# Query stacks loaded in two halves, and one wide masked maximum for each head of a diagonal bank

## The diff under test

The two loads of a query stack (eight heads, 256 KB in each of six transfers) become loads of four heads each, with a semaphore for each unit, and the first maximum bank of a unit waits for its own four heads. The projections of q move one step forward, that of v's transposes goes behind them, and the splitting of the first q section moves one step forward. For a diagonal bank the reduction of the free keys followed by a masked 128-wide maximum for each head becomes one masked maximum over all keys of each head; the mask is 512 wide, zero up to its last 128 columns, in bf16. The table of partial maxima has two columns in place of three.

```diff
@@ -92,8 +92,8 @@
 WO_STEPS = 4, 7, 10, 12
 XT_STEPS = 13, 15, 16, 17
 KV_STEPS = 19, 21
-VT_STEP = 22
-Q_STEPS = 23, 24, 25, 27
+Q_STEPS = 22, 23, 25, 27
+VT_STEP = 24
 
 
 
@@ -126,7 +126,7 @@
 SUMSQ_STEP = 3
 RMS_STEP = 7
 SCALE_STEPS = [8, 9, 14, 16]
-PART_STEPS = [22, 23, 25, 26, 27, 30]
+PART_STEPS = [22, 23, 24, 25, 27, 30]
 
 FIRST_JOBS = [("xT", 0), ("xT", 1), ("xT", 2), ("xT", 3), ("kv", 0), ("kv", 1), ("q", 0), ("q", 1), ("vT", 0),
               ("q", 2), ("q", 3)]
@@ -212,7 +212,7 @@
         bias_sb = sb("bias_sb", [P, DM])
         ident = sb("ident", [P, P])
         ident_bf = sb("ident_bf", [P, P], BF16)
-        causal = sb("causal", [P, P])
+        causal = sb("causal", [P, CHUNK], BF16)
         minus_half = sb("minus_half", [P, TILES])
         magic_sb = sb("magic_sb", [P, 1])
         minus_magic = sb("minus_magic", [P, 1])
@@ -229,12 +229,12 @@
         qst = [sb(f"qst{h}", [SROWS, 8, SEQ], BF16) for h in range(HALVES)]
         kst = [sb(f"kst{p}", [SROWS, NKV, SEQ], BF16) for p in range(2)]
         vst = [sb(f"vst{p}", [P, TILES, NKV, VW]) for p in range(2)]
-        maxes = sb("maxes", [P, NKV * TILES, 3])
+        maxes = sb("maxes", [P, NKV * TILES, 2])
         minus_max = sb("minus_max", [P, NKV * TILES])
         max_rest = sb("max_rest", [P, NKV * TILES])
         max_parts = sb("max_parts", [P, 3, NKV * TILES], BF16)
         max_rows = sb("max_rows", [3 * NKV * TILES, P], BF16)
-        masked = sb("masked", [P, 2, NKV, P], BF16)
+        masked = sb("masked", [P, 2, CHUNK], BF16)
         prob = sb("prob", [P, 3, NKV, CHUNK])
         w8_sb = prob[:, 0].bitcast(I32).rearrange("p (h n) w -> p h (n w)", h=HALVES)
         o_sb = sb("o_sb", [P, CHUNK])
@@ -303,10 +303,8 @@
         part3 = sem("part3")
         parts_out = sem("parts_out")
         k_in = sem("k_in")
-        q0_in = sem("q0_in")
+        q_in = [sem(f"q{u}_in") for u in range(UNITS)]
         first_out = sem("first_out")
-        first_in = sem("first_in")
-        q1_in = sem("q1_in")
         bank_full = sem("bank_full")
         bank_read = sem("bank_read")
         max_done = sem("max_done")
@@ -389,8 +387,9 @@
 
             def store_parts(sec, b):
 
-                if not (isinstance(b, int) and b == 0):
-                    wait_apart(sp, (k_in, q0_in, q1_in)[sec], b * 96)
+                if b:
+                    for landed in ((k_in,), q_in[0:2], q_in[2:4])[sec]:
+                        sp.wait_ge(landed, b * 96)
 
                 sp.wait_ge(part3, b * 6 + 2 * sec + 2)
                 n = (NKV, 8, 8)[sec] * DH
@@ -400,16 +399,17 @@
 
                 sp.wait_ge(parts_out, b * 48 + 16 * sec + 16)
                 for t, part in enumerate(order):
-                    src = scratch[sec, 0:heads * DH, part].rearrange("(h d) n -> d h n", d=DH)
-                    sp.dma_start(stack[t * DH:(t + 1) * DH, 0:heads], src).then_inc(landed, 16)
+                    src = scratch[sec, heads.start * DH:heads.stop * DH, part].rearrange("(h d) n -> d h n", d=DH)
+                    sp.dma_start(stack[t * DH:(t + 1) * DH, heads], src).then_inc(landed, 16)
 
             Q_ORDER, K_ORDER = (0, 0, 0, 1, 1, 2), (0, 1, 2, 0, 1, 0)
 
             def load_k(b, par):
-                load_stack(kst[par], 0, NKV, K_ORDER, b, k_in)
+                load_stack(kst[par], 0, slice(0, NKV), K_ORDER, b, k_in)
 
             def load_q(half, b):
-                load_stack(qst[half], 1 + half, 8, Q_ORDER, b, (q0_in, q1_in)[half])
+                for j, heads in enumerate((slice(0, NKV), slice(NKV, 8))):
+                    load_stack(qst[half], 1 + half, heads, Q_ORDER, b, q_in[2 * half + j])
 
             def load_max(u, b):
 
@@ -427,7 +427,7 @@
             for heads, out_ in ((slice(0, NKV), first_out), (slice(NKV, 8), parts_out)):
                 at = slice(heads.start * DH, heads.stop * DH)
                 sp.dma_start(scratch[1, at], parts[at, 1]).then_inc(out_, 16)
-            for heads, out_, value, in_ in ((slice(0, NKV), first_out, 16, first_in), (slice(NKV, 8), parts_out, 32, q0_in)):
+            for heads, out_, value, in_ in ((slice(0, NKV), first_out, 16, q_in[0]), (slice(NKV, 8), parts_out, 32, q_in[1])):
                 sp.wait_ge(out_, value)
                 for t, part in enumerate(Q_ORDER):
                     src = scratch[1, heads.start * DH:heads.stop * DH, part].rearrange("(h d) n -> d h n", d=DH)
@@ -478,7 +478,7 @@
 
                     wait_apart(pe, free["kv"], b * 2 + 2)
                     pe.wait_ge(free_v, b * 2 + 2)
-                elif before:
+                if before:
                     wait_read(pe, *before)
                 if kind == "xT":
 
@@ -535,14 +535,7 @@
                 if i % NMB == 0:
                     if u == 0:
                         pe.wait_ge(k_in, b * 96 + 96)
-                        if isinstance(b, int) and b == 0:
-                            pe.wait_ge(first_in, 96)
-                        else:
-                            pe.wait_ge(q0_in, b * 96 + 96)
-                    if u == 1 and isinstance(b, int) and b == 0:
-                        pe.wait_ge(q0_in, 96)
-                    if u == 2:
-                        pe.wait_ge(q1_in, b * 96 + 96)
+                    pe.wait_ge(q_in[u], b * 96 + 96)
                 g = i % RING
 
                 if i >= RING or not (isinstance(b, int) and b == 0):
@@ -922,16 +915,15 @@
                 n = len(heads)
                 view = ps_m[:, g, 0:n * length].rearrange("p (j k) -> p j k", j=n)
                 table = maxes[:, :, :].rearrange("p (j t) s -> p j t s", j=NKV)[:, heads[0]:heads[0] + n, qt]
-                free_keys = length - P if diag else length
-                if free_keys:
-                    last = dve.tensor_reduce(table[:, :, 1 if diag else 0:(1 if diag else 0) + 1], view[:, :, 0:free_keys],
-                                             AX.X, ALU.max)
                 if diag:
-                    if i >= 2 or not (isinstance(b, int) and b == 0):
-                        wait_apart(dve, bank_read, b * UNITS * NMB + i - 1)
+                    if i >= 2 or b:
+                        dve.wait_ge(bank_read, b * UNITS * NMB + i - 1)
                     for m in range(n):
-                        last = dve.tensor_tensor_reduce(masked[:, i % 2, m], view[:, m, free_keys:length], causal[:, :], 1.0, NEG,
-                                                        ALU.add, ALU.max, table[:, m, 2:3])
+                        last = dve.tensor_tensor_reduce(masked[:, i % 2, m * length:(m + 1) * length], view[:, m, :],
+                                                        causal[:, CHUNK - length:CHUNK], 1.0, NEG, ALU.add, ALU.max,
+                                                        table[:, m, 1:2])
+                else:
+                    last = dve.tensor_reduce(table[:, :, 0:1], view, AX.X, ALU.max)
                 last.then_inc(bank_read, 1)
                 if k == NMB - 1:
                     dve.wait_ge(bank_read, b * UNITS * NMB + i + 1)
@@ -1067,7 +1059,7 @@
             pool.affine_select(out=ident[:, :], in_=ident[:, :], compare_op=ALU.not_equal, fill=1.0, base=0,
                                pattern=[[-1, P]], channel_multiplier=1)
 
-            pool.affine_select(out=causal[:, :], in_=causal[:, :], compare_op=ALU.is_ge, fill=NEG, base=0,
+            pool.affine_select(out=causal[:, CHUNK - P:CHUNK], in_=causal[:, CHUNK - P:CHUNK], compare_op=ALU.is_ge, fill=NEG, base=0,
                                pattern=[[-1, P]], channel_multiplier=1).then_inc(built, 1)
             pool.wait_ge(built, 2)
             pool.tensor_copy(ident_bf[:, :], ident[:, :])
```

## The computation

```python
q5 = q.reshape(b, reps, KV_HEADS, n, D_HEAD)
scores = jnp.einsum('brknd,bkmd->brknm', q5, k) / scale
causal = jnp.tril(jnp.ones((n, n), dtype=bool))
scores = jnp.where(causal, scores, jnp.float32(-jnp.inf))
p = jax.nn.softmax(scores, axis=-1)
s = jnp.einsum('brknm,bkmd->brknd', p, v)
...
x = _layernorm(x + _L0_attn_ref(x, ...), axis=-1)      # attention already adds x
x = _layernorm(x + _L0_ffn_ref(x, ...), axis=-1)       # int8, one scale for all batches
```

## The kernel as it stood

| | |
|---|---|
| median of 3 runs | 1321.06 us (1317.73 to 1327.88) |
| profiled execution | 1317.25 us, span 1315.5 us, mean granted TensorE clock 0.932 |
| TensorE busy | 1151.6 us, 88% of the span |
| VectorE busy | 1049.1 us, 80% |
| ScalarE busy | 915.5 us, 70% |
| GpSimd busy | 418.1 us, 32% |
| chain that ended last | TensorE 57%, DMA 11%, VectorE 10%, GpSimd 7% |

### Profiler output for the unedited kernel

One profiled execution on the slowest core, in us unless ns is written; L12 is line 12 of the kernel. 1 busy time (PEld: TensorE's weight loads), 2 busy tenths in 40 slices (PEclk: granted clock), 3 DMA queues, 4 the chain that ended last, 5 costly groups with the idle time before them and its releaser, 6 DMA issues.

```text
span 1315.5 us, 23418 instructions
## 1 busy us (share of the span) xinstructions
PE 1151.6 (88%) x7460; PEld 503.6 (38%) x7460; DVE 1049.1 (80%) x3829; ACT 915.5 (70%) x2138; POOL 418.1 (32%) x628
## 2 busy tenths in 40 slices
PE   5599979998999989998999899998999899985552
PEld 2123423543344334542354334433444344323441
DVE  5688769886988868887988698887888798933895
ACT  4057757785778758686778577876878576874785
POOL 2013522243222512352234322251235212111774
PEclk9579989998999989998999899998999899998676
DMA  3732642106030513024210503051302430000133
GB/s 109 147 50 65 182 81 35 17 10 101 26 51 1 96 39 50 2 44 91 37 15 14 96 27 50 1 102 34 50 2 62 74 43 8 2 2 0 37 108 112
DMA packets 44250, 68.23 MB, mean 52 GB/s; under 512 B 8672, under 2 KB 25824, under 8 KB 44128
## 3 DMA queue, kind: packets, MB, share of 16 engines
q1 hardware_dynamic: 44128, 66.74, 25.9%
HBM read 41.81 MB, written 24.12 MB: 50 GB/s over the span
## 4 chain that ended last, share of the span: by engine, by line
PE 57%; DMA 11%; DVE 10%; POOL 7%; issue 6%; ACT 6%; SPq 2%; POOLq 0%; ACTq 0%; DVEq 0%
PE ps_o L583 17%; PE ps_t L565 15%; PE ps_m L551 15%; DMA qst<-scratch 7%; DVE maxes L927 4%; PE ps_j L527 4%; ACT prob L749 3%; DMA scratch<-parts 3%; DVE masked L933 2%; PE ps_j L494 2%; POOL rest L1100 2%; POOL parts L1106 2%; PE ps_j L514 2%; POOL prob L1144 1%; SPq L404 1%
## 5 line engine op out<-in xcount | busy, mean ns | idle before, releaser
L749 ACT ACTIVATE prob<-ps_t 128x512 f32<-128x512 f32 (+3 forms) x1536 | 686.3, 496 | 300.0 <-PE ps_t L565 297.8
L927 DVE TENSOR_REDUCE maxes<-ps_m 128x1 f32<-128x512 f32 (+3 forms) x1152 | 627.7, 568 | 80.2 <-PE ps_m L551 74.2
L551 PE MATMUL ps_m<-kst,qst 96*128 96x512 bf16 (+3 forms) x1536 | 459.1, 340 | 69.5 <-DMA qst<-scratch 63.0
L565 PE MATMUL ps_t<-qst,kst 99*128 99x512 bf16 (+3 forms) x1536 | 486.3, 333 | 3.3 <-DMA qst<-max_rows 1.5
L1144 POOL TENSOR_SCALAR_AFFINE_SELECT prob<-prob 128x512 f32<-128x512 f32 x256 | 162.6, 635 | 640.0 <-ACT prob L749 640.0
L583 PE MATMUL ps_o<-prob,vst 128*32 128x512 f32 (+3 forms) x3072 | 333.8, 507 | 3.8 <-ACT o_sb L758 2.5
L933 DVE CUSTOM_DVE_ANT_0 masked<-ps_m,causal 128x128 bf16<-128x128 f32 x1024 | 266.3, 282 | 73.9 <-PE ps_m L551 72.6
L551 PEld LDWEIGHTS ps_m<-kst,qst 96*128 96x128 bf16 x1536 | 143.2, 99 | 331.0 <-issue 138.4
L565 PEld LDWEIGHTS ps_t<-qst,kst 99*128 99x128 bf16 x1536 | 149.1, 99 | 190.0 <-ACT prob L749 117.9
L583 PEld LDWEIGHTS ps_o<-prob,vst 128*32 128x32 f32 x3072 | 62.1, 109 | 130.0 <-issue 78.5
L933 DVE DVE_READ_ACCUMULATOR2_ANT maxes<- 128x1 f32 x1024 | 85.0, 83 | 0.0
(11 more groups left out here) (124 smaller groups left out, 893.7 us busy)
## 6 DMA issues: line engine op xcount, KB each, us to landing
qst<-scratch SPq DMA_DIRECT2D x90, 256.0 KB, 8.3
scratch<-parts SPq DMA_DIRECT2D x15, 768.0 KB, 3.4
rows<-in_L_attn_x_dram SPq DMA_DIRECT2D x8, 1024.0 KB, 8.5
kst<-scratch SPq DMA_DIRECT2D x48, 128.0 KB, 4.2
out_dram<-s_sb SPq DMA_DIRECT2D x4, 1024.0 KB, 4.5
out_dram<-resid SPq DMA_DIRECT2D x4, 1024.0 KB, 4.5
scratch<-parts SPq DMA_DIRECT2D x10, 384.0 KB, 3.5
qst<-scratch SPq DMA_DIRECT2D x12, 128.0 KB, 5.8
```

What stands on the lines that cost most here:

```text
L551: last = pe.matmul(ps_m[:, g, n * length:(n + 1) * length], qst[u // 2][0:KROWS, NKV * (u % 2) + j, qt * P:(qt + 1) * P], kst[par][0:KROWS ...
L565: pe.matmul(ps_t[:, i % RING, q0:CHUNK], kst[par][:, head, kt * P:(kt + 1) * P], qst[u // 2][:, NKV * (u % 2) + head, c * CHUNK + q0:(c + ...
L749: act.activation(prob[:, n % 3, head, q0:CHUNK], ps_t[:, i % RING, q0:CHUNK], ACT.Exp, scale=DH ** -0.5).then_inc(exped, 1)
L927: last = dve.tensor_reduce(table[:, :, 1 if diag else 0:(1 if diag else 0) + 1], view[:, :, 0:free_keys], AX.X, ALU.max)
```

## Forecast, written ahead of the run

The prediction took TensorE as the fullest engine, in lockstep with VectorE and ScalarE and halted once per batch by a transfer. It summed 1321 - 43 - 15 + 3 = 1266 us, between 1246 and 1288 us.

## On the chip

The kernel now needs 4.4% less time.

| | before | after |
|---|---|---|
| median | 1321.1 us (1317.73 to 1327.88) | 1262.61 us (1261.72 to 1265.61) |
| ratio | | 0.9555, 95% interval 0.9514 to 0.9596 |
| profiled span, mean granted clock | 1315.5 us, 0.932 | 1259.7 us, 0.952 |
| TensorE busy | 1151.6 us | 1137.5 us |
| VectorE busy | 1049.1 us | 1010.8 us |

The kernel became faster by 58.5 us. The trace's answer for the score products of the maximum pass, now L544, answers to the earlier trace rows; it lists what the engine's idle time before them ended on, in us and times.

A forecast was written before the change was run, and what follows sets the result against it.

The forecast's parts named there:

- main cause: Score products of the maximum pass: first unit waits for four heads only, so TensorE's query-stack waits inside the loop go, 43 us.
- the first four heads landing some 6 us earlier: Query loads: half the bytes, sharing the queue in order, land the heads needed first some 6 us earlier.
- Seven waits of 6.2 us, 43 us in all, should go: TensorE before the maximum pass's score products: the seven query-stack waits inside the loop vanish, saving 43 us.
- 20 us to the start: First batch's query-stack wait: already split, so the remaining 20 us of the 63.0 us stays.
- 15 us through VectorE: Maximum pass: of VectorE's 38 us saving, about 15 us reach the end, as TensorE waited 135 us for VectorE.
- VectorE's own saving: Diagonal banks of the maximum pass: one instruction fewer each, 0.06 us apiece, 38 us of VectorE.
- 0.565 us for a 512-wide reduction: VectorE's maximum pass: 512-wide reductions come every 0.565 us, so one costs its elements plus some 0.06 to 0.08 us.
- Either the split or the earlier step would nearly cover the wait: Query stack: loads landing some 6 us earlier, or the section ready about 3 us earlier, each nearly covers 6.2 us.
- 3 us for denser splitting steps: ScalarE and GpSimd: sections split one step earlier, beside the masks, add some 3 us.
- The forecast's way to a slower end: VectorE's wide masked maximum at half rate with bf16 mask: 250 us more, about 1500 us; any slower end had chance 0.03.

## Afterwards

### Why the prediction was right

The forecast of 1266 us was met (1262.61 us), with the main cause right and two sizes off in opposite directions, so that the closeness is in part luck.

**Main cause: TensorE no longer waits for a whole query stack once in each batch.** Before, TensorE stood for 63.0 us in eight waits until query stacks had landed; 16.1 us were at the start and 46.9 us in seven waits of the loop. With the load in two halves and a semaphore for each unit, 1.8 us of the 46.9 are left. The split loads alone, with the steps and the maximum pass as before, gave 1263.7 us, 58.1 us less than the 1321.76 us beside them, and that is the whole change within the noise. The forecast had the first four heads landing some 6 us earlier; in batch 3 they landed 8.0 us after the first load was issued, where the whole stack took 14.4 us.

**Seven waits of 6.2 us, 43 us in all, should go: right, and a little small.** The waits were 5.65 to 9.58 us, 46.9 us together, of which 45.1 us went. The forecast took 6.2 us for each from batch 3 and left 20 us to the start, where 16.1 us were. The other engines run dry in such a wait: in batch 3, from 604 to 608 us, TensorE, VectorE and ScalarE had no busy time at all.

**Left out: the clock behind the wait.** In the wait of batch 3 the granted clock fell to 0.50 (1.2 GHz), and TensorE worked at it for about 3.4 us more. With 25 products in each wait, added only to keep TensorE busy, the kernel took 14.9 us less, though it did more. That is 2.1 us for each wait, beside the wait itself. With the split alone 3.1 us of the 46.9 were left; 43.8 + 14.9 = 58.7 us is about what it measured (58.1 us). TensorE's busy time points the same way: for the same 7460 products it was 1151.6 us before and 1140.7 us with the split alone. The Trainium skill says the same in "TensorE: Matmul & The Clock Gate", section "HAM oscillation — how this bites in real kernels": a wait for a transfer lets the clock fall and the work after it starts cold. The trace agrees, with 0.50 in the windows up to 612 us for a wait that ended at 608.6 us.

**15 us through VectorE: mis-sized, it was 4.9 us.** The size of VectorE's own saving was right: 38 us forecast, 38.3 us measured (1049.1 to 1010.8 us). The change takes away 640 instructions and no columns, and 38.3 us are 0.06 us for each. The masked maxima cost their columns and some 0.08 us when they follow one another; 512-wide ones came 0.61 us apart. (The forecast's 0.565 us for a 512-wide reduction came from a row of four reductions, of which three are 512 wide and one is 256; 512-wide ones start 0.60 to 0.62 us apart. The sum does not use it.) By the Trainium skill, "Vector Engine (DVE) Microarchitecture Reference", the paragraph "Rate slope and fixed cost", it is 1.0417 ns for each column and about 75 ns for each instruction, and the trace agrees. The fault was to read 135 us of "idle until VectorE" as time that TensorE lost. Nearly all of that is the idle time of the weight loads (PEld), and the products (PE) waited 2.9 us, in the list of waits of the kernel before (us in total, times, longest us):

```profile
PEld ps_m L551 <- DVE maxes L933: 94.6, 175, 1.3
PEld ps_m L551 <- DVE maxes L927: 37.4, 68, 1.1
PE ps_m L551 <- DVE maxes L933: 2.3, 9, 0.3
PE ps_m L551 <- DVE maxes L927: 0.6, 1, 0.6
```

Before the change, from 190 to 1160 us, the products were busy 923 of 970 us, and six waits for query stacks make up 37 of the missing 47 us. That leaves 10 us, less than the 15 of the forecast. With the wide maximum alone the kernel took 1316.83 us against 1321.76 us (ratio 0.997, interval 0.9945 to 0.9995), and VectorE idled 34 us longer for TensorE's products.

**Either the split or the earlier step would nearly cover the wait: right for the split, wrong for the step.** With the projections and splitting one step earlier alone, the waits stayed at 63.8 us and the kernel took 1322.56 us (ratio 1.001, interval 0.9989 to 1.0031). In batch 3 the section was stored 3.5 us earlier, but the store then queued behind the six loads of the key stack and took 7.8 us in place of 3.3 us until the query loads could be issued.

**3 us for denser splitting steps: seen in the trace, not in the time.** With the earlier steps alone the store of the key section came 1.7 us later in each batch. The measured time bounds the cost and the gain of the move together at about 0.3%, either way.

**The forecast's way to a slower end, a masked maximum at half the rate because its mask is bf16, did not come:** the forecast put that at about 1500 us. 0.61 us for 512 columns with the bf16 mask and 0.21 us for 128 with the f32 mask are both 1.04 ns for each column and 0.08 us.

So the sum of 43 + 15 - 3 = 55 us came close to 58.5 us partly by luck: 10 us too much for VectorE made up for most of the clock's 14.9 us, which it left out.

### What to carry to other kernels

Where an engine waits for one consumer's share of a larger load, give that share its own transfers and its own semaphore before moving the producer earlier; moving the producer earlier gained nothing here, because its store then met other loads in the queue. Price a wait of TensorE with the time at half clock that follows it, here 2.1 us for a wait of 6 us. And before an engine's saving is passed on to the end, look whether the idle time that names it is that of the products or only of the weight loads.

### What was not expected of the hardware

- Useless work made the kernel faster: 175 products of 96 x 512 in the waits took the time from 1321.76 to 1306.87 us, because the granted clock stayed at 1.00 around five of seven waits. At the fourth, with 1.67 us of waiting left behind the products, it still fell to 0.50, from 608 to 610 us.
- The products' busy time is modelled: the page gives 0.34 us for one on average, but 512-wide ones start 0.22 us apart. "PEld idle until VectorE" was 132 us while the products lost 3 us. The Trainium skill, "Perfetto Trace Analysis", section "Tensor Engine Instruction (MATMUL, LD_WEIGHTS)", has both: the end of a product is an estimate, and weight loads may be pulled ahead of products in flight.
- A store of 768 KB that landed in 3.3 us, 8 us after the six key loads of 128 KB each were begun, took 7.8 us when it was issued 2.75 us after the first of them on the same queue.
